# Small-head attentions on four groups of 32 rows: stacked operands by matmul, score pairs, and maxima tiles around the value matmuls

### What does this kernel compute?

```python
q, k, v = split(x @ W_qkv + b_qkv)             # heads: (2, 16, 512, 8)
q, k = rope(q), rope(k)                        # layer 2: by position; layer 3: by head; layer 0: none
scores = einsum('bhqd,bhkd->bhqk', q, k) * 8 ** -0.5
# layer 2 alone: scores of keys behind the query are masked
scores = scores - max(scores, axis=-1)
attn = exp(scores) / sum(exp(scores))
ctx = einsum('bhqk,bhkd->bhqd', attn, v)
out = ctx.reshape(2, 512, 128) @ W_proj + b_proj
```

### Which lines change?

The separate projection stage, the stacking DMAs and the per-head copies of the keys go. Each head gets its own group of 32 rows: 24 of products, 2 of the maximum, 6 of zeros. Two matmuls with constant 0/1 matrices spread the high and low parts of a unit's q or k into these rows (`expand`), and ScalarE copies them out. Maxima tiles and scores are matmuls over 32 rows; two score tiles of different row groups fill two banks, and one exponential covers both. The maxima are added to the query rows by matmuls (`place_maxima`). Six maxima tiles run before the unit that interleaves with them; one stands on each side of a group of value matmuls, and in the steps without such a group a 128-row matmul (`keep_clock`) precedes the odd tile. In layer 2 the mask moves to VectorE for the maxima and to GpSimd for the probabilities, and rotation uses projections with swapped columns; in layer 3 the rotation is folded into the weights. The constants are loaded in parts. The diff is cut; removed lines of the old attention are those printed above.

```diff
+    for name, blocks in (("q_hi_rows", (0, 2)), ("q_lo_rows", (1,)), ("k_hi_rows", (0, 1)), ("k_lo_rows", (2,))):
+        put(name, sum((col == 32 * head + DH * i + dim).astype(np.float32) for i in blocks))
+    put("one_rows", (row % 32 == 24) | (row % 32 == 25))
...
+    def keep_clock(pe, to, n=1):
         for _ in range(n):
+            pe.matmul(to.rearrange("p (a b) -> p a b", b=P), identb[:, :],
                       identb[:, :].unsqueeze(1).broadcast_to([P, 4, P]), start=True, stop=True)
...
-    def project_stage(source, wq, wk, wv, bq, bk, bv, cos=None, sin=None, restore=False):
-    def attention_stage(scale, causal=False, guard=False):
...
+    def attention_stage(source, w_qkv, bq, bk, bv, turned=False, folded=False, causal=False, guard=False):
...
         NJ = 4
+        units = [(b, g) for b in range(B) for g in range(4)]
         NU = len(units)
+        NS = 8
+        NT_M = QT * NJ
+        AHEAD = 3
+        MX, PVB = (4, 5, 6), 7
+        COPY, TURN, EXPAND, FLUSH, SPLIT, ROWS = 1, 2, 3, 5, 5, 6
...
+        def stacked(u, n):
+            if n == 1:
+                return k_all[:, u, :]
+            tile, at = (sel_flat, u) if u < 4 else ((gate_parts, u - 4) if u < 6 else (x_lo, u - 6))
+            return tile[:, at * S:(at + 1) * S]
...
+        s_items = [("expand", 0), ("expand", 1), ("rows", 0)]
+        m_items = [("max", 0, i) for i in range(NT_M)] + [("max", 1, i) for i in range(2 * AHEAD)]
+        for u in range(NU):
+            for s in range(NS):
+                s_items.append(("scores", u, s))
+                n = u * NT_M + 2 * (s + AHEAD)
+                m_items += [("max", 1 + m // NT_M, m % NT_M) for m in (n, n + 1) if 1 + m // NT_M < NU]
+                if s == TURN and u >= 1:
+                    m_items.append(("turn", u - 1))
+                if s == EXPAND and u + 2 < NU:
+                    s_items.append(("expand", u + 2))
+                if s == FLUSH and u >= 1 and flush_of(u - 1):
+                    s_items.append(("flush", u - 1))
+                if s == ROWS and u + 1 < NU:
+                    s_items.append(("rows", u + 1))
+        m_items.append(("turn", NU - 1))
+        s_items.append(("flush", NU - 1))
+        s_at = {item: i for i, item in enumerate(s_items)}
+        m_at = {item: i for i, item in enumerate(m_items)}
+        def s_bank(item):
+            return 2 * (s_at[item] % 2)
+        def m_bank(item):
+            return bank[:, MX[m_at[item] % 3], :]
+        def max_tile(u, i):
+            q, j = divmod(i, NJ)
+            return q, (j + 2) % NJ
+        def maxima_of(u, s):
+            n = u * NT_M + 2 * (s + AHEAD)
+            return [(1 + m // NT_M, m % NT_M) for m in (n, n + 1) if 1 + m // NT_M < NU]
         with nc.Block() as block:
             @block.tensor
             def _(pe):
...
+                def expand(u):
+                    b, g = units[u]
+                    r = slice(32 * g, 32 * g + 32)
+                    s_free(("expand", u))
+                    for n in range(2):
+                        pe.wait_ge(*lo_done.at(2 * b + n + 1))
+                        to = bank[:, s_bank(("expand", u)) + n, :]
+                        pe.matmul(to, rows_of[n][0][r, :], his[n][r, tok(b)], start=True, stop=False)
+                        pe.matmul(to, rows_of[n][1][r, :], los[n][r, tok(b)], start=False, stop=True
+                                  ).then_inc(*ex_done.up())
+                def max_one(u, i, fillers=0):
+                    q, j = max_tile(u, i)
+                    if i == 0:
+                        pe.wait_ge(*stack_done.at(2 * u + 2))
+                    m_free(("max", u, i))
                     keys = (q + 1) * P if causal else S
+                    r = slice(32 * j, 32 * j + 32)
+                    to = m_bank(("max", u, i))
+                    for _ in range(fillers):
+                        keep_clock(pe, to)
+                    ins = pe.matmul(to[:, 0:keys], stacked(u, 0)[r, q * P:(q + 1) * P], stacked(u, 1)[r, 0:keys],
+                                    start=True, stop=True)
                     ins.then_inc(*mx_done.up())
+                def place_maxima(u):
                     pe.wait_ge(*mp_done.at(u + 1))
+                    s_free(("rows", u))
+                    if u == 0:
+                        pe.wait_ge(*late_used.at(2))
+                    at = s_bank(("rows", u))
+                    pe.matmul(bank[:, at, :], ident_r, stacked(u, 0), start=True, stop=False, skip_group_check=True)
                     for q in range(QT):
+                        ins = pe.matmul(bank[:, at, q * P:(q + 1) * P], max_flat[:, q, :], ident_r, start=False,
+                                        stop=True, skip_group_check=True)
                     ins.then_inc(*mt_done.up())
+                def scores(u, s):
+                    kt, jj = divmod(s, 2)
+                    if s == 0:
                         pe.wait_ge(*m_ready.at(u + 1))
+                    s_free(("scores", u, s))
                     lo = kt * P if causal else 0
+                    for a in range(2):
+                        j = 2 * jj + a
+                        r = slice(32 * j, 32 * j + 32)
+                        to = bank[:, s_bank(("scores", u, s)) + a, :]
+                        ins = pe.matmul(to[:, lo:S], stacked(u, 1)[r, kt * P:(kt + 1) * P], QM[r, u % 2, lo:S],
+                                        start=True, stop=True)
                     ins.then_inc(*st_done.up())
                 def values(u, kt):
                     b, g = units[u]
+                    pe.wait_ge(*(cut_done if causal else exp_done).at(u * NS + 2 * kt + 2))
+                    if kt == 0:
+                        if u == 0:
+                            pe.wait_ge(*proj_used.at(2))
+                        else:
+                            pe.wait_ge(*o_ready.at(u))
                     lo = kt * P if causal else 0
                     for j in range(NJ):
+                        ins = pe.matmul(bank[32 * j:32 * j + 32, PVB, lo:S], v_aug[:, b * QT + kt, 4 * g + j, :],
+                                        probs[:, kt % 2, j, lo:S], start=(kt == 0), stop=(kt == QT - 1))
                     ins.then_inc(*pv_done.up())
...
+                weights_here(pe)
+                if folded:
+                    pe.matmul(bank[:, 2, 0:2], K("rot"), cols[:, C_AT["l3_bqkv"][0]:C_AT["l3_bqkv"][0] + 2],
+                              start=True, stop=True).then_inc(*bias_in.up())
+                for n in range(2):
+                    for swapped in range(2 if turned else 1):
+                        project(0, n, swapped, proj)
+                project_values(0)
+                project_values(1)
+                for u in range(2):
+                    expand(u)
+                for i in range(3):
+                    max_one(0, i, 3 * (i % 2 == 0))
+                pe.wait_ge(*stack_done.at(4 if turned else 2))
+                for n in range(2):
+                    for swapped in range(2 if turned else 1):
+                        project(1, n, swapped, late)
+                for i in range(3, NT_M):
+                    max_one(0, i, 3 * (i % 2 == 0))
+                for i in range(2 * AHEAD):
+                    if i == 2:
+                        place_maxima(0)
+                    max_one(1, i, 3 * (i % 2 == 0))
                 for u in range(NU):
+                    for s in range(NS):
+                        scores(u, s)
+                        for v, i in maxima_of(u, s):
+                            if i % 2 == 1 and s % 2 == 1 and u * QT + s // 2 >= 1:
+                                values(*divmod(u * QT + s // 2 - 1, QT))
+                            max_one(v, i, i % 2 == 1 and s % 2 == 0)
+                        if not maxima_of(u, s) and s % 2 == 1:
+                            values(*divmod(u * QT + s // 2 - 1, QT))
+                        if s == TURN and u >= 1:
                             turn_result(u - 1)
+                        if s == EXPAND and u + 2 < NU:
+                            expand(u + 2)
+                        if s == FLUSH and u >= 1 and flush_of(u - 1):
                             flush(u - 1)
+                        if s == ROWS and u + 1 < NU:
+                            place_maxima(u + 1)
                 values(NU - 1, QT - 1)
                 turn_result(NU - 1)
                 flush(NU - 1)
...
+                def rotate(b, n):
+                    f = feats[n][:, tok(b)]
+                    tmp = y_feat[:, tok((b + n) % 2)]
+                    sig = (proj, late)[b]
+                    dve.wait_ge(*sig.at(2 * n + 1))
+                    dve.tensor_tensor(f, feat_bank(n), K("l2_cos"), ALU.mult).then_inc(*step_sig.up())
+                    dve.wait_ge(*sig.at(2 * n + 2))
+                    step(dve.tensor_tensor(tmp, feat_bank(n, True), K("l2_sin"), ALU.mult))
+                    if b == 1:
+                        dve.sem_inc(*late_used.up())
```

(226 more changed lines are left out.)

317 lines of the change are left out of this document (119 added, 198 removed).

### What does the profiler show before the change?

One profiled execution on the slowest core, in us unless ns is written; L12 is line 12 of the kernel. 1 busy time (PEld: TensorE's weight loads), 2 busy tenths in 40 slices (PEclk: granted clock), 3 DMA queues, 4 the chain that ended last, 5 costly groups with the idle time before them and its releaser, 6 DMA issues. The chain is left out here.

```text
span 1880.1 us, 21585 instructions
## 1 busy us (share of the span) xinstructions
PE 1590.3 (85%) x7245; PEld 989.7 (53%) x7245; DVE 1209.1 (64%) x2558; ACT 915.9 (49%) x1633; POOL 429.5 (23%) x362
## 2 busy tenths in 40 slices
PE   4887699996999999978946996979798988699787
PEld 2443477773444444457823554867575755244443
DVE  5664699996566666637464454747686867666344
ACT  2665377783444444422322563436565655266422
POOL 3221233320000000003211221324342433322110
PEclk8899799999999999998775898979899989799879
DMA  6000101002232222200013000010000000300000
GB/s 205 18 1 1 68 35 45 34 1 68 64 72 67 68 68 68 67 4 1 1 45 67 1 1 7 1 45 35 22 34 23 23 1 1 67 1 1 1 1 11
DMA packets 28562, 63.13 MB, mean 34 GB/s; under 512 B 6667, under 2 KB 9125, under 8 KB 27941
## 3 DMA queue, kind: packets, MB, share of 16 engines
q1 hardware_dynamic: 28021, 60.59, 11.6%
q10 hardware_dynamic: 432, 1.18, 0.3%
HBM read 26.62 MB, written 0.52 MB: 14 GB/s over the span
## 5 line engine op out<-in xcount | busy, mean ns | idle before, releaser
L1154 DVE TENSOR_REDUCE neg_max<-bank 128x1 f32<-128x512 f32 (+3 forms) x384 | 216.6, 617 | 156.5 <-PE bank L1057 91.6
L1218 ACT ACTIVATE probs<-bank 128x512 f32<-128x512 f32 (+3 forms) x384 | 193.1, 544 | 130.3 <-PE bank L1088 77.6
L1732 PE MATMUL bank<-operands,KS 128*128 128x512 f32 x768 | 224.3, 401 | 12.8 <-DVE operands L1772 12.7
L1772 DVE TENSOR_TENSOR operands<-att_feat,operands 128x512 fp32r<-128x512 f32 x256 | 224.1, 875 | 0.5
L1782 DVE TENSOR_TENSOR att_feat<-att_feat,bank 128x512 f32<-128x512 f32 x256 | 175.2, 684 | 48.4 <-ACT att_feat L1756 38.7
L1715 PE MATMUL bank<-QM,KS 128*128 128x512 f32 x512 | 205.3, 405 | 0.0
L1057 PE MATMUL bank<-KS,QM 96*128 96x512 f32 (+3 forms) x384 | 167.2, 486 | 43.7 <-ACT KS L1208 36.6
L1040 POOL TENSOR_SCALAR KS<-att_feat,consts 96x512 fp32r<-96x512 f32 x72 | 111.4, 1563 | 307.3 <-PE bank L1088 153.8
L1088 PE MATMUL bank<-QM,KS 128*128 128x512 f32 (+3 forms) x384 | 153.2, 432 | 24.3 <-ACT QM L1199 22.1
L1732 PEld LDWEIGHTS bank<-operands,KS 128*128 128x128 f32 x768 | 140.4, 188 | 57.8 <-DVE operands L1772 29.1
L1744 ACT CAST operands<-att_feat 128x512 fp32r<-128x512 f32 x256 | 157.0, 613 | 9.7 <-DVE att_feat L1782 9.5
(11 more groups left out here) (300 smaller groups left out, 2774.2 us busy)
## 6 DMA issues: line engine op xcount, KB each, us to landing
probs<-in_experts SPq DMA_DIRECT2D x32, 512.0 KB, 3.1
KS<-operands SPq DMA_DIRECT2D x96, 128.0 KB, 2.4
att_feat<-operands SPq DMA_DIRECT2D x63, 128.0 KB, 3.0
sel<-operands SPq DMA_DIRECT2D x48, 128.0 KB, 2.4
QM<-operands SPq DMA_DIRECT2D x24, 128.0 KB, 2.4
gate_parts<-operands SPq DMA_DIRECT2D x24, 128.0 KB, 2.4
weights<-in_weights SPq DMA_DIRECT2D x1, 2560.0 KB, 16.4
weights<-in_weights SPq DMA_DIRECT2D x1, 1992.0 KB, 7.5
```

The costliest lines, as they stand in the source:

```text
L1154: ins = dve.tensor_reduce(o, bank[:, MX_BANKS[n % NX], 0:keys], X_AXIS, ALU.max, negate=True)
L1218: act.activation(probs[:, kt % 2, j, lo:S], bank[:, ST_BANKS[m % NS], lo:S], ACT.Exp, scale=scale).then_inc(*exp_done.up())
L1732: ins = pe.matmul(bank[:, 6 + hf, :], weight_part(n, w)[:, fs], h_part[:, m % 4, x, :].bitcast(F32R), start=False, stop=(n == first + expe ...
L1772: dve.tensor_tensor(h_part[:, i % 4, 1, :].bitcast(F32R), h_buf[:, i % 3, :], h_part[:, i % 4, 0, :], ALU.subtract).then_inc(*lo_ok.up())
```

### What were the times without the change?

| what | value |
|---|---|
| profiled execution, its own time | 1881.86 us |
| its span | 1880.1 us |
| TensorE busy | 1590.3 us (85%) |
| VectorE busy | 1209.1 us (64%) |
| ScalarE busy | 915.9 us (49%) |
| GpSimd busy | 429.5 us (23%) |
| reductions of the maxima, line 1154 | 384 instructions, 216.6 us |
| exponentials, line 1218 | 384 instructions, 193.1 us |
| maxima matmuls, line 1057 | 384 instructions, 167.2 us |
| score matmuls, line 1088 | 384 instructions, 153.2 us |

### What was expected?

The prediction took TensorE as the bound. Savings of 45 us (unmasked units), 20 us (masked attention) and 24 us (three starts) summed to 89 us, giving 1,790 us, with a range from 1,745 to 1,838 us.

### What happened to the run time?

The changed kernel takes 1971.26 us against 1881.84 us (medians of four executions each).

The account below looks back on a forecast made before the run.

Parts of the forecast that it names:

- TensorE sets the pace: Long stretch of the first attention, before the change: TensorE busy 104.48 of 117.00 us, VectorE 75.35, ScalarE 77.85, clock 0.97.
- That is 13 us ... I expect 13.3 us a unit: Unmasked attentions: TensorE work per unit sums to 13 us, so 13.3 instead of 16.1 us; 16 units give back 45 us.
- The overlap of a pair of score matmuls: Main loops: sixteen score matmuls, paired on different groups of 32 rows, cost 1.9 instead of 3.9 us if each pair overlaps.
- The starts, 24 us: Start of each attention: DMA round trip and masked copies go, low-clock fillers eat part; three starts give 24 us.
- The masked attention, about 20 us: The attention with the mask: it loses its mask matmuls and gives about 20 us.
- The strongest way to the other side: Attention stretches: 32-row matmuls don't overlap, TensorE gets its lower clock; unit 18 us or more, kernel about 1,900 us; slower 0.05.

### Why was the prediction wrong?

The prediction was 1,790 us, between 1,745 and 1,838 us; the kernel took 1971.26 us. **The main cause is TensorE's granted clock.** The change put the maxima and score matmuls on 32 of the 128 rows, and in all three changed attentions the clock stood at 0.50 for nearly the whole length (before: 0.97, 0.90 and 0.98 in their long stretches). With the same instructions over 128 rows the clock was 1.00 in the main stretches of all three and the kernel took 1814.73 us, some 157 us less, although each of those matmuls uses more of the array. That kernel sums over four heads and so does not compute the attention; with only the maxima matmuls on 128 rows, which keeps the results, it took 1822.58 us.

- *"TensorE sets the pace"*: right, and more so than before. It was busy for 150.88 of 151.00 us in the first attention, while VectorE waited 71.0 us and ScalarE 38.7 us for it between 60 and 200 us.
- *"That is 13 us ... I expect 13.3 us a unit"* (a unit is four heads of one batch row, 16.1 us before): this is the step that failed. It took spacings read at a clock of 0.97 for work on other rows, and the sum held no term for the clock at which that would run. At 0.50 a unit took 24.6 us. Where the changed loop ran at the full clock (with only the maxima of the starts on 128 rows) it took 14.3 us, and 11.5 us with the mask. So the count of work was 1.0 us low; the clock cost over 10 us a unit.
- *The overlap of a pair of score matmuls, 1.9 instead of 3.9 us a unit*: the row groups do overlap, and the 32-row loop at the full clock took 14.3 us a unit against 15.7 us with 128 rows everywhere. That is 1.4 us where 2.0 were forecast. From one group of value matmuls to the next, with nothing but maxima, scores and a filler between, it took 2.70 us against 3.27 us; where the transposes or the placing of the maxima stood between, also full-height work, only 3.63 against 3.73 us and 3.88 against 3.98 us. And a 32-row tile starts 0.32 us after a filler (the 128-row matmul of `keep_clock`), where filler and 128-row tile follow each other at 0.23 us on average (105.17 to 105.62 us for the two, in the kernel with 128 rows everywhere). The Trainium skill's TensorEngine Tiling (Tiling Modes, Key Properties) says that a change of tiling mode drains the engine; the 0.32 against 0.23 us agree with it. With only the maxima on 128 rows and the scores on 32, a unit took 16.3 us, longer than with either kind alone: from a maxima tile to the scores and back it took 0.43 us each way, against 0.34 and 0.23 us with 128 rows everywhere.
- *The starts, 24 us*: from the first projection matmul to the first score matmul the three starts took 106.5 us in sum before and 81.8 us in the kernel with 128 rows everywhere, where the clock was full, but 93.0 us in the changed kernel. So the mechanism and, at the full clock, its size were right (24.7 us); at the lower clock 13.5 us were left.
- *The masked attention, about 20 us*: it lost 16.4 us in the changed kernel. At the full clock (with only the maxima of the starts on 128 rows) it took 118.7 us from the first projection matmul to the last copied result, against 160.1 us before, some 7 us of the difference in its start. So this term was mis-sized too; the kernel before stood at 0.50 in this attention from 993 to 1048 us, which the forecast, read from the first attention, did not count.
- *The strongest way to the other side*, the lower clock with no overlap and a unit of 18 us, about 1,900 us, with a chance of 0.05: the right mechanism, far too unlikely and too cheap. The matmuls did overlap, and yet the clock fell. It was also mis-sized: by an estimate from these clocks, 15 us of TensorE work at half the clock are 30 us and 13 us are 26 us, not 18 us; 24.6 us were measured.

The Trainium skill's TensorE: Matmul & The Clock Gate (Part 1, What's actually happening) says that the clock is set by how busy TensorE has been. Read as busy time, that would have promised the full clock here; this case's trace has 150.88 busy of 151.00 us at 0.50, so the measurement decides against that reading.

What brings the clock down is shown only in part. The order of the work and its fillers alone don't, as the same order over 128 rows ran at 1.00. Score pairs on 32 rows that overlap don't either, as long as the maxima have 128 rows. No kernel here has 32-row maxima that don't overlap with anything, so the height and the overlap of the maxima are not told apart. With 32-row loops after a 128-row start, one execution had an attention at 1.00 through its units and another at 0.50, and the kernel took anything from 1802.66 to 1923.85 us; the fastest of these is within the range of the forecast. With 32-row starts and 128-row maxima in the loops, the masked attention stayed at 0.50 from its start to its end. What decides in such a mixture stays open.

The unchanged stages between the second and third attentions grew by 27.0 us in the profiled execution, at a clock of 0.83 where it was 0.90 before. It does not follow from the lower clock of the attentions alone: without the fillers of the loops, with the attentions at 0.50 as well, these stages took 456.2 us at 0.89, against 453.5 us before and 480.4 us after. Why the clock was lower there in that execution stays open.

### What carries over to other kernels?

A matmul's spacing holds only for the clock at which it was read. Before work is moved to a few rows of the array, ask what then keeps the higher clock, and price the plan at both levels: here the same loop cost 14.3 or 24.6 us a unit. Where small matmuls stand between full-height ones, the overlap that row groups give is small (1.4 us of a unit here). Full rows can then be the faster form where the extra terms do no harm, as for the maxima here, which need only be a shift that cancels in the softmax (1822.58 against 1971.26 us). Scores would need zeros in the rows of the other heads; no changed kernel here was run in that form.

### What was not expected of the hardware?

- TensorE busy for 100% of a stretch of 151 us, at the lower clock throughout.
- More work per instruction made the kernel faster: maxima over 128 rows instead of 32 took it from 1971.26 to 1822.58 us.
- 128-row fillers aren't a sure cure. Four a unit did nothing for the clock and cost 43 us in the kernel (1928.3 us without them, at 0.50 in all three attentions); with sixteen a unit one attention ran at 1.00 and another at 0.50 in the same execution.
- A filler between 32-row tiles cost 0.68 us at half the clock, where 512-column matmuls of one kind start 0.43 us apart at that clock.
